# Four more K tiles per chunk as three rounded passes, in a recommender's interaction tower

**Profiler page.** The page is one execution under the profiler, slowest core; times in us unless marked ns, Lnnn a source line. Parts: engine busy times, 40 slices in busy tenths (PEclk is TensorE's granted clock), DMA queues, the critical chain, the costliest instruction groups (busy, mean ns, idle before and its releaser), DMA issues.

```text
span 1275.2 us, 15965 instructions
## 1 busy us (share of the span) xinstructions
PE 1214.3 (95%) x3928; PEld 742.7 (58%) x3928; DVE 1087.4 (85%) x1009; ACT 773.2 (61%) x956; POOL 921.9 (72%) x613
## 2 busy tenths in 40 slices
PE   0489999999999999999999999999999999999998
PEld 0256666666666666666666666666666666666542
DVE  0569999999999999999999999999999999999730
ACT  1246667766666666666666667666666776666521
POOL 6457877777877877778778877778787777755420
PEclk9889999999999999999999999999999999999997
DMA  8887667656665666556766666556666765563100
GB/s 141 162 166 146 122 129 145 138 118 127 129 146 120 127 140 147 123 120 121 148 128 127 131 145 134 123 117 139 133 127 125 146 143 122 119 127 83 37 0 0
DMA packets 97448, 156.96 MB, mean 123 GB/s; under 512 B 74539, under 2 KB 85291, under 8 KB 89558
## 3 DMA queue, kind: packets, MB, share of 16 engines
q1 hardware_dynamic: 87158, 153.85, 58.0%
q0 software_dynamic: 10240, 2.64, 2.4%
HBM read 152.57 MB, written 3.87 MB: 123 GB/s over the span
## 4 chain that ended last, share of the span: by engine, by line
PE 93%; DMA 3%; POOL 2%; issue 1%; SPq 1%; ACT 0%; DVE 0%; ACTq 0%; POOLq 0%
PE ps_layer L640 90%; POOL emb L369 1%; PE self_ps L675 1%; DMA x_shift<-x_rows 1%; DMA emb<-table,rows_now 1%; PE ps_layer L675 1%; PE h_turned L675 1%; PE h_straight L675 1%; DMA x_rows<-emb 1%; SPq L286 1%; POOL z_lo L381 0%; DVE z_nat L555 0%; DMA bases_sb<-bases 0%; ACT z_pool L466 0%; ACT x_quad L466 0%
## 5 line engine op out<-in xcount | busy, mean ns | idle before, releaser
L381 POOL TENSOR_TENSOR z_lo<-z_pool,z_hi 128x1024 fp32r<-128x1024 f32 x256 | 609.5, 2393 | 208.2 <-ACT z_hi L431 203.9
L640 PE MATMUL ps_layer<-z_nat,w_all 128*128 128x512 f32 (+1 forms) x1344 | 622.2, 595 | 49.1 <-DVE z_nat L555 49.1
L640 PE MATMUL ps_layer<-z_hi,w_hi 128*128 128x512 f32 (+1 forms) x832 | 433.6, 521 | 5.0 <-ACT z_hi L431 5.0
L431 ACT ACTIVATE z_hi<-z_pool 128x1024 fp32r<-128x1024 f32 x256 | 270.5, 1057 | 251.7 <-DVE z_pool L555 246.6
L640 PEld LDWEIGHTS ps_layer<-z_nat,w_all 128*128 128x128 f32 (+1 forms) x1344 | 254.8, 190 | 273.5 <-issue 246.0
L369 POOL DMA_INDIRECT emb<-table,rows_now x320 | 306.9, 959 | 95.6 <-issue 57.0
L640 PE MATMUL ps_layer<-z_hi,w_lo 128*128 128x512 f32 (+1 forms) x832 | 329.6, 396 | 0.0
L640 PE MATMUL ps_layer<-z_lo,w_hi 128*128 128x512 f32 (+1 forms) x832 | 262.1, 396 | 0.5 <-POOL z_lo L381 0.5
L555 DVE TENSOR_TENSOR z_nat<-x_quad,h_straight 128x1024 f32<-128x1024 f32 x128 | 152.8, 1214 | 85.4 <-ACT h_straight L442 83.2
L640 PEld LDWEIGHTS ps_layer<-z_hi,w_hi 128*128 128x128 f32 (+1 forms) x832 | 157.7, 190 | 94.2 <-issue 54.1
L640 PEld LDWEIGHTS ps_layer<-z_hi,w_lo 128*128 128x128 f32 (+1 forms) x832 | 157.6, 189 | 87.3 <-issue 61.5
(11 more groups left out here) (46 smaller groups left out, 304.6 us busy)
## 6 DMA issues: line engine op xcount, KB each, us to landing
x_quad<-x_rows SPq DMA_DIRECT2D x128, 640.0 KB
x_shift<-x_rows SPq DMA_DIRECT2D x96, 546.0 KB
x_self<-x_rows SPq DMA_DIRECT2D x96, 78.0 KB
emb<-table,rows_now POOLq DMA_INDIRECT x320
x_rows<-emb SPq DMA_DIRECT2D x160, 20.0 KB
w_all<-w SPq DMA_DIRECT2D x12, 160.0 KB, 7.0
w_all<-w SPq DMA_DIRECT2D x4, 144.0 KB, 7.2
x_rows<-emb SPq DMA_DIRECT2D x32, 18.0 KB
```

The source lines that it names most:

```text
L381: nc.gpsimd.tensor_tensor(part(z_lo, job, c, q), z_of(job, c, q), part(z_hi, job, c, q).bitcast(F32), ALU.subtract).then_inc(lo_made[PSPLI ...
L431: nc.scalar.activation(part(z_hi, job, c, q), z_of(job, c, q), ACT.Copy).then_inc(hi_made[kind], 1)
L640: return nc.tensor.matmul(ps[bank][:], w[0:rows, at + t, :], v[0:rows, t, :], start=first and j is jobs[0] and t == 0, stop=last and j is ...
```

**Starting point.**

| | before |
|---|---|
| median of 3 runs | 1270.29 us (1269.92 to 1277.64) |
| the profiled execution's own time | 1277.06 us, span 1275.2 us |
| PE (TensorE) busy | 1214.3 us, 95% |
| DVE (VectorE) busy | 1087.4 us, 85% |
| POOL (GpSimd) busy | 921.9 us, 72% |
| ACT (ScalarE) busy | 773.2 us, 61% |
| the chain that ended last | PE 93%, DMA 3%, POOL 2% |
| low part on GpSimd, L381 | 256 of 128x1024, 2393 ns each |
| low part on VectorE, L562 | 160, 1221 ns each |
| gather, L369 | 320, 959 ns each |

**Reference program.**

```python
e = jnp.stack([tbl_0[ids[:, 0]], ..., tbl_38[ids[:, 38]]], axis=1)   # 1024 x 39 x 16
h = x                                                                # x is e
for i, (W, b) in enumerate(zip(Ws, bs)):                             # 3 layers, 128 outputs each
    z = jnp.einsum('bfd,bgd->bfgd', x, h)
    cur = jax.nn.relu(jnp.einsum('bfgd,fgl->bld', z, Wr) + b[None, :, None])
    h = cur[:, :64]            # not after the last layer
...
h = jnp.concatenate([z, dense_ctx], axis=1)
h = jnp.maximum(h @ W_top1 + b_top1, 0.0)
h = jnp.maximum(h @ W_top2 + b_top2, 0.0)
y = h @ W_top3
```

**Change tried.** In layer 1 the jobs by kind go from 4 N, 4 Q and 2 S to 3 N, 5 Q and 2 S; in layer 2 from 4 N, 4 Q and 2 S to 3 N, 4 Q and 3 S. Layer 0 stays. The kinds are put in a new order, GpSimd subtracts one more low part at the end of its layer 1, and one gather of the block of six that follows is moved in between its second and third low parts of layer 2.

```diff
 GROUPS = {0: "N2 S2 N2 N1",
-          1: "N2 Q2 N2 S2 Q2" + " N2 Q2 S2 N2 Q2",
-          2: "N2 N2 Q2 S2 Q2" + " N2 Q2 S2 N2 Q2"}
+          1: "N2 Q2 S2 Q2 N2" + " Q2 S2 Q2 N2 Q2",
+          2: "N2 S2 Q2 N2 Q2" + " S2 N2 Q2 S2 Q2"}
 
 
 def layer_jobs(layer):
@@ -397,10 +397,13 @@
                     if more:
                         gather(q + 3, 1, 2)
                     split_lo(lo1[3], c, q)
+                    split_lo(lo1[4], c, q)
                     if more:
-                        gather(q + 3, 2, 8)
+                        gather(q + 3, 2, 7)
                     split_lo(lo2[0], c, q)
                     split_lo(lo2[1], c, q)
+                    if more:
+                        gather(q + 3, 7, 8)
                     split_lo(lo2[2], c, q)
                     if more:
                         gather(q + 3, 8, 9)
```

**Forecast.** TensorE was taken to bound the kernel; a 35.5 us loop plus a 1.40 split pair gave 36.9, plus 0.2 to 0.5 about 37.3 against 36.1. Over 29 chunks 24 to 38 us, less some 2: 1301 us, range 1284 to 1314.

**After the run.** The edit cost 8.8% of the run time.

The changed kernel takes 1384.28 us (median of 4 runs, 1380.76 to 1387.38) beside 1270.75 us for the kernel before on the same chip: ratio 1.088, 95% interval 1.083 to 1.093. That is 113 us slower; 1301 was predicted, with a range up to 1314.

A forecast was written before the change was run, and what follows sets the result against it.

The forecast's parts named there:

- its own work falls by 0.62 us per chunk: TensorE, all 32 chunks: two pairs converted per chunk, 2 x 0.31 us less work, about 20 us in all, not expected to arrive.
- VectorE's lead is set anew in each chunk by the relu of layer 1: End of layer 1: VectorE waits once per chunk for the relu (32 waits, 83.2 us), which resets its lead over TensorE.
- A stall of about 1.5 us at the second Q job of layer 1: Layer 1, second low part: GpSimd's come 4.32 us apart, TensorE's uses only 2.80, so TensorE stalls about 1.5 us.
- just what the prediction had for the whole change: Whole chunk: predicted length about 37.3 us against 36.1, over the 29 chunks that still gather.
- nine products and two subtractions ahead of the last product: VectorE in layer 2: what it still issues before its last product, followed by ScalarE's relu and high parts, then GpSimd.
- the denser GpSimd work late in layer 2 and the fifth low part: GpSimd, late layer 2 and layer 1's added low part: expected to add 0.2 to 0.5 us to the 36.9 us chunk.
- The sum as written: Whole kernel: 24 to 38 us more over 29 gathering chunks, some 2 us returned by the last chunks, about 1301 us.

**Why the prediction was wrong.**

The main cause of the 113 us, with about 80 of them, is the new order of layer 2: S jobs stand second and sixth, where ScalarE is still at its relus. VectorE waits 0.82 and 1.15 us per chunk for their high parts, it comes to its last product of layer 2 2.08 us later (15.19 us instead of 13.11), and GpSimd's low parts behind it, spaced by gathers, starve TensorE. With all counts kept and only the order of layer 2 changed (the S jobs moved to places four, seven and nine) the kernel took 1304.5 us, a ratio of 1.023 to the kernel before instead of 1.088. That order also takes one of VectorE's subtractions (1.1 us) from ahead of the eighth job, so the 80 us belong to the order and not to the two waits alone. With the gathers also taken from between the low parts of layer 1 it took 1272.5 us, the time of before: that stall is the other 32 us. Point by point:

- TensorE bounds the kernel before, and its own work falls by 0.62 us per chunk: held. After, 39.9 us per chunk less 4.32 of waits leave 35.6, against 36.2. A natural pair of tiles was priced at 1.71 us and a split one, with its six matmuls, at 1.40, or 0.233 us each. The Trainium skill says in "FP8 and Floating Point Precision" (TensorE Precision Notes) that true fp32 takes 4 passes, and in "TensorE: Matmul & The Clock Gate" (Wait — 56ns, not 53.3ns?) that matmuls of 512 columns start 215.7 ns apart at full clock. Worked out from these, an estimate is 8 x 0.216 = 1.73 us for the two tiles of the natural pair, which agrees with the trace's 1.71. At the same pace the six passes of the split pair would take 1.29, which does not agree, and the measured 1.40 decides.
- VectorE's lead is set anew in each chunk by the relu of layer 1: held. The wait was there 32 times before (83.2 us) and is there 33 times after (90.5 us).
- A stall of about 1.5 us at the second Q job of layer 1, because its low part stands behind a row copy and a gather on GpSimd while only 2.80 us of TensorE's work lie between the first two Q jobs: held. It measured 1.53 us, 1.28 of it marked as idle. With the first two S jobs of layer 2 put elsewhere and the whole rest of the change kept, the chunk took 37.3 us, just what the prediction had for the whole change; taking the gathers from between these low parts, with the rest of the change kept, gave 1.4 us per chunk back.
- The step that failed: "In layer 2 it still issues nine products and two subtractions ahead of the last product." The count was right, and was taken for the time: VectorE's waits for the high parts of these two subtractions were put at nothing, without a reason. Both had moved nearer to ScalarE's relus, and the prediction did not look up when their high parts would be made. They cost VectorE 0.82 and 1.15 us per chunk. ScalarE's turned relu (2.6 us) and the `r` relu (0.7) ran from 603.41 to 606.73, and the high part for the second job of layer 2 came behind them.
- From that, the mis-sized term: "the denser GpSimd work late in layer 2 and the fifth low part should add 0.2 to 0.5 us". TensorE lost 2.36 us at low parts within layer 2 and 0.43 at the first Q of layer 1, 2.8 in all. GpSimd could not catch up: behind each late low part came a gather, so the last two of layer 2 and the first of layer 1 started 3.5 us apart (618.32, 621.82, 625.38), while TensorE wanted them 2.80 and 3.11 us apart. The chunk took 39.9 us instead of 37.3, and 2.6 us over some 30 chunks is most of the miss of 83 us.
- The sum as written does not quite come out: 1.2 us over 29 chunks less 2 gives 1303 us and not 1301, and its terms give 29 to 38 us where it says 24 to 38. Neither bears on the miss.
- Layer 2's change alone lengthened the chunk by 2.5 us and layer 1's alone by 1.0, of 3.7 together. In single runs they cost 68 and 27 us. The 0.2 us per chunk that neither makes alone was not taken apart.

Two more theories fell. That GpSimd's added low part costs it alone: the run with layer 2's change alone has no low part more on GpSimd and lost 68 us. That the number of rounded passes costs it: the two reordered kernels (1304.5 and 1272.5 us) have them all. Why the best of these orders only equals the kernel before, although TensorE's own work is 20 us less, is argued from its trace, not shown. The gathers now stand in a block right ahead of the first low part of layer 2, GpSimd goes from them to that low part and the next without a pause for either's high part, and small waits of TensorE at the low parts use up the 0.6 us. Its last chunks, which issue no gathers, take 35.7 us against 36.2 on average.

**What to carry to other kernels.**

When a work item changes kind or place, ask of each engine that feeds it when its operand will be made, not only how many operations stand ahead: two waits of about 1 us on VectorE, which stood idle 2.45 us in every chunk before, went through to TensorE, since the low parts had been ready only 0.4 to 0.6 us ahead of their use. The order of jobs that brought them cost 2.6 us per chunk (39.9 us against 37.3). In a loop where one engine's lead is set anew each round, add up the path from that reset to each use, with the in-order neighbours (here relus and gathers) written in between. And an item moved earlier in an in-order queue can make its neighbours wait for its own input; moving two high parts ahead of relus was to save 60 us and saved 10 to 14 (ratio 1.077 instead of 1.088).

**What the runs showed of the hardware.**

TensorE's granted clock fell behind some short stalls, and not behind others that were as long. With two high parts moved ahead of ScalarE's relus and the gathers taken from between the low parts of layer 1, TensorE stood about 0.56 and then 1.36 us in every chunk that gathers, with only four passes between. In one such chunk its granted clock was 0.86 in the stretch of 4 us with the second of these stalls and 0.71 in the next. From the start of the natural pair's four matmuls at 486.54 to the next row's start (489.17) it took 2.63 us; in the changed kernel the same two rows are 1.31 us apart (616.98 and 618.29). So it ran at 1.2 GHz instead of 2.4. The Trainium skill ("TensorE: Matmul & The Clock Gate", Part 1: The HAM clock gate) says that there are just these two levels; the doubled time of the pair agrees.

This came in 10 of the chunks, which took 39.5 to 39.7 us instead of 38.7, and not in the others, where the stalls are as long: in the chunk before, 0.56 and 1.37 us, the granted clock is 1.00 throughout. The changed kernel stood longer in sum, 4.3 us per chunk, but in five places with longer runs of passes between them, and its stretches of 150 us show 1.00. What decides between the chunks no run here shows.
